# The q projections of the next head pair evicted by VectorE alone

**Profiler page.** How to read it: one execution, slowest core, us unless ns; L and a number is a source line. 1 busy time by engine, 2 the same in 40 slices (tenths; PEclk the granted TensorE clock), 3 DMA queues, 4 the chain that set the end, 5 groups by cost and what they waited for, 6 DMA issues and landing times.

```text
span 436.4 us, 10431 instructions; the slowest of 8 cores (431.1 to 436.4 us)
## 1 busy us (share of the span) xinstructions
PE 337.9 (77%) x3833; PEld 272.5 (62%) x3833; DVE 307.7 (71%) x810; ACT 289.0 (66%) x426; POOL 223.5 (51%) x187
## 2 busy tenths in 40 slices
PE   3776988888889888988556994175899997779593
PEld 2554666666667676767456984154776666668593
DVE  1577898968888979896812879845677777727542
ACT  2469899978989999998701436337677777617342
POOL 3008687885889998998950002004366666810000
PEclk9969899989999999998957998559899999959798
DMA  6324599998999999999995001072487978840000
GB/s 153 84 60 110 132 181 204 176 223 201 192 199 169 219 226 232 197 218 224 187 237 140 0 2 48 0 253 72 91 149 150 150 139 150 174 106 0 0 2 12
DMA packets 214386, 59.62 MB, mean 137 GB/s; under 512 B 203712, under 2 KB 212800, under 8 KB 214336
## 3 DMA queue, kind: packets, MB, share of 16 engines
q1 hardware_dynamic: 214336, 58.96, 69.8%
HBM read 8.48 MB, written 0.13 MB: 20 GB/s over the span
## 4 chain that ended last, share of the span: by engine, by line
PE 28%; ACT 21%; DVE 19%; issue 10%; DMA 10%; POOL 8%; SPq 2%; DVEq 0%; POOLq 0%; ACTq 0%
POOL hl_job L602 7%; DMA pT_job<-hl_job 7%; PE big L798 5%; ACT hl_two L993 4%; ACT probs L994 4%; ACT p_job L984 3%; ACT v_all L898 3%; DVE probs L1130 3%; DVE p_job L1116 3%; ACT hl_job L982 2%; DMA pT_two<-hl_two 2%; PE small L641 2%; PE big L641 2%; DVE v_all L1066 2%; DVE k_lo L1026 2%
## 5 line engine op out<-in xcount | busy, mean ns | idle before, releaser
L602 POOL TENSOR_TENSOR hl_job<-p_job,hl_job 128x128 f16<-128x128 f32 (+7 forms) x128 | 160.3, 1290 | 35.8 <-DVE hl_job L1250 21.3
L984 ACT ACTIVATE p_job<-p_job,neg_max 128x128 f32<-128x128 f32 (+7 forms) x128 | 92.1, 763 | 0.8 <-DVE neg_max L1116 0.8
L615 POOL TENSOR_TENSOR hl_two<-probs,hl_two 128x1024 f16<-128x1024 f32 (+1 forms) x32 | 52.6, 1652 | 63.8 <-DVE hl_two L1239 31.2
L805 PE MATMUL av<-v_all,pT_job 128*128 128x65 f16 x576 | 63.9, 199 | 14.5 <-DMA pT_job<-hl_job 13.8
L1116 DVE CUSTOM_DVE_ANT_0 p_job<-big,mask 128x1024 f32<-128x1024 f32 (+3 forms) x64 | 64.8, 1018 | 10.8 <-PE big L798 10.1
L805 PEld LDWEIGHTS av<-v_all,pT_job 128*128 128x128 f16 x576 | 54.9, 100 | 27.8 <-issue 25.7
L982 ACT ACTIVATE hl_job<-p_job,neg_max 128x1024 f16<-128x1024 f32 (+3 forms) x64 | 63.0, 984 | 8.9 <-DVE neg_max L1116 6.2
L806 PE MATMUL av<-v_all,pT_job 128*128 128x64 f16 x576 | 63.8, 200 | 0.0
L807 PE MATMUL av<-v_all,pT_job 128*128 128x65 f16 x576 | 63.6, 198 | 0.0
L807 PEld LDWEIGHTS av<-v_all,pT_job 128*128 128x128 f16 x576 | 55.8, 103 | 0.0
L806 PEld LDWEIGHTS av<-v_all,pT_job 128*128 128x128 f16 x576 | 55.5, 101 | 0.1
(11 more groups left out here) (380 smaller groups left out, 936.9 us busy)
## 6 DMA issues: line engine op xcount, KB each, us to landing
h_nat<-in_L_ffn_h_w SPq DMA_DIRECT2D x2, 1024.0 KB, 10.3
pT_job<-hl_job SPq DMA_TRANSPOSE x64, 4.9
w_qk<-in_L_attn_Wqkv_w SPq DMA_DIRECT2D x2, 512.0 KB, 4.4
w_nat<-in_L_ffn_w_w SPq DMA_DIRECT2D x3, 256.0 KB, 6.9
x_tok<-in_x SPq DMA_DIRECT2D x2, 256.0 KB, 4.2
w_qk<-in_L_attn_wq SPq DMA_DIRECT2D x8, 64.0 KB, 3.1
w_qk<-in_L_attn_wk SPq DMA_DIRECT2D x8, 64.0 KB, 4.0
w_vo<-in_L_attn_wv SPq DMA_DIRECT2D x1, 512.0 KB, 6.7
```

Source lines behind the costliest of these rows:

```text
L602: nc.gpsimd.tensor_tensor(hl_of(n, e)[:, WIDTH + columns.start:WIDTH + columns.stop], p_of(n, e)[:, columns], hl_of(n, e)[:, columns], ALU ...
L615: nc.gpsimd.tensor_tensor(part_of(h, m, 1), probs[:, h % 2, SLOT_KEYS[m]], part_of(h, m, 0), ALU.subtract).then_inc(pl_done, 1)
L805: mm(out, ph, v[:, 0:D + 1], start=start, stop=False)
L984: nc.scalar.activation(place, place, ACT.Exp, scale=-1.0, bias=bias).then_inc(exp_done, 1)
```

**Timings so far.**

| | us |
|---|---|
| time before, median of 3 runs (438.81 to 442.3) | 440.92 |
| profiled execution, its own time | 438.23 |
| its span, slowest core | 436.4 |
| TensorE matmul busy | 337.9 (77%) |
| VectorE busy | 307.7 (71%) |
| ScalarE busy | 289.0 (66%) |
| GpSimd busy | 223.5 (51%) |

**Reference program.**

```python
q, k, v = (proj(wq), proj(wk), proj(wv))            # x @ w.T, split in 16 heads
scores = jnp.einsum('bhqd,bhkd->bhqk', q, k) * scale
scores = jnp.where(causal, scores, -jnp.inf)
probs = jax.nn.softmax(scores, axis=-1)
out = jnp.einsum('bhqk,bhkd->bhqd', probs, v)
```

**Change tried.** The two q items of each of the pairs 1 to 7 are marked "D" instead of "AD": ScalarE skips them, and VectorE first copies the bank into the high part, waits for that copy by its own counter, and then subtracts. Pair 0, which is prepared before the rounds in the wide ring, and all k items stay as they were.

```diff
@@ def pair_items(p, ring):
     yield "item", "qkw", (p,), "AD", ring
-    for kind in "kq":
+    for kind, who in (("k", "AD"), ("q", "AD" if ring is WIDE_RING else "D")):
         for half in range(2):
-            yield "item", kind, (p, half), "AD", ring
+            yield "item", kind, (p, half), who, ring
@@ VectorE's item(), kind q or k
                     r = slice(half * BANK, (half + 1) * BANK)
-                    rest((q_lo if kind == "q" else k_lo)[p % 2][:, r], ps, (q_hi if kind == "q" else k_hi)[p % 2][:, r])
+                    hi = (q_hi if kind == "q" else k_hi)[p % 2][:, r]
+                    if "A" not in who:
+                        link(nc.vector.tensor_copy(hi, ps))
+                    rest((q_lo if kind == "q" else k_lo)[p % 2][:, r], ps, hi)
```

**Forecast.** No engine alone bounds the work; the wait ending last in the q round does, with VectorE's low parts on the path. About 6 us over 7 rounds, less about a third, gives 440.9 + 4 = 445 us, range 440 to 449.

**Effect.** Run time went up by 0.94%.

The changed kernel took 444.72 us (median of 9 runs), the kernel before 440.3 us beside it (9 runs); the ratio is 1.0094, 95% interval 1.0061 to 1.0128. The change costs 0.9%, about 4 us; the interval allows 2.7 to 5.6 us.

A forecast was written before the change was run, and what follows sets the result against it.

The forecast's parts named there:

- That VectorE and not the fuller ScalarE lies on the path: q round: VectorE's low parts of q are on the path; ScalarE, though the fuller engine, waits just behind VectorE.
- The idle 0.62 us: q round, after VectorE's first BIG negation: VectorE idles until TensorE fills the second q bank; the first copy partly fits there.
- two links behind the low parts: After VectorE's low parts at 118.62: second BIG negation releasing ScalarE's exponential at 119.53, and TensorE's LITTLE scores at 118.73.
- The size per round: VectorE from 116.60: four instructions and two waits take about 2.85 us against 2.02, 0.8 to 0.9 us later per q round.
- the 6 of the prediction: Delay of VectorE's low parts summed over 7 q rounds: about 6 us if nothing gives it back.
- The third given back: About a third of the 6 us returns through ScalarE's exponential about 1.1 us earlier and VectorE's vanished high-part waits.
- The way to the other side: ScalarE is the real limit; about half of 7 x 1.3 us returns, VectorE's copies fit idle time: about 437 us; no separate chance.

**Why the prediction was right.**

**The main cause.** In the q round of each pair TensorE's next scores (LITTLE, the short row tile) wait for VectorE to free the two PSUM banks of q. The copies lengthen that stretch of VectorE: the second negation of the long row tile (BIG) starts 3.55 us after the first instead of 2.90, in six rounds, and 3.52 instead of 2.07 in the first, 5.35 us in all. ScalarE's 7.2 us less work do not shorten these rounds, and the kernel takes 444.7 instead of 440.3 us. That position and not the number of copies counts is shown by two kernels with 7 copies each. With the first bank alone on VectorE the kernel took 441.01 us (1.0027 times the kernel before beside it), with 2.90 us from negation to negation: VectorE had waited 0.62 us anyway, for ScalarE to make just this copy. With the second bank alone it took 444.34 us (1.0112 times) and 3.52 us: before, ScalarE had made this copy while VectorE subtracted in the first bank.

**That VectorE and not the fuller ScalarE lies on the path** was right. In the changed kernel ScalarE waits 1.79 us for the second negation. Loaded with an idle copy in the old place it still waits 0.64 us, and on the median core each of the first seven pairs takes as long as without that load, to 0.2 us; the whole kernel took 444.12 us (1.0111 times the kernel before beside it, against 1.0094 without the load). But the reading that ScalarE waited just behind VectorE already in the kernel before was not so: in the round that was read it came free at 119.49, just when the maximum that it needs was ready, with no idle time. The 1.79 us of waiting came with the change.

**The idle 0.62 us** were read wrong. The prediction let VectorE wait there for TensorE to fill the second bank, and spoke apart from it of some rounds with a wait for ScalarE's high part, to be counted as given back. The 0.62 us are that wait: the first subtraction starts at 117.23, 0.10 us after ScalarE's copy of its bank ended (117.13), though the bank was full at 116.50. So the wait is there in six of the seven rounds, it does go away, and it is the same 0.62 us into which the first copy had already been put; the prediction used it twice.

**What hangs on VectorE.** The prediction named two links behind the low parts, the second BIG negation with ScalarE's exponentials, and the LITTLE scores that need the bank. It did not say which one binds. With the evictions moved behind that negation the exponentials came 2.67 us earlier and the banks 0.87 us later, and the kernel took 453.62 us (1.0315 times the kernel before beside it). So the bank binds, and earlier exponentials do not make up for a later bank. What they would cost if they alone came later, no run here tells.

**The size per round** was a little off. In the prediction it was the copy priced at 0.65 us with two waits, a stretch of 2.85 us where 2.02 had been, and 0.8 to 0.9 us more in each of 7 rounds. The copy shows 0.68 to 0.69 us in the profile, but an instruction that does not need the one before it starts 0.61 us after that one (94.28 to 94.89), and the subtraction that needs the copy 0.72 us after it (93.56 to 94.28), so the stretch is 2.68 us and the round 0.65 us longer. The Trainium skill (Perfetto Trace Analysis, Optimizing Scalar/DVE Operations) says that the end part of a VectorE instruction's profiled time overlaps with the next instruction; the trace agrees, with 0.61 us from start to start for 0.69 shown. The first q round, which the sum took like the others, has no idle time before the q work and cost 1.45 us. The two misses meet: 5.35 us in all against the 6 of the prediction.

**The third given back** is not shown, in size or in reason. The prediction let ScalarE's earlier exponentials and the vanished wait for the high part pay it; the kernel with the idle copy on ScalarE shows that the first pays nothing in these rounds, and the second was already in the price of the first copy. The measured cost, 2.7 to 5.6 us by the interval, leaves room for all of the 5.35 us. If a part did not arrive, it went in the later pairs: in one profiled execution each, pairs 4 and 5 got 0.6 us longer instead of 1.3, the last pair with the work behind it 1.4 us shorter, and all rounds of the first layer's heads together 3.8 us longer. There TensorE waits for the DMA that turns the probabilities, and those waits were shorter (the median core 12.0 us before and 8.6 after, between 50 and 225 us), as would be if a later consumer met the same transfer; that they take up the difference is not shown. So the forecast of 4 us hit the measured 4 partly by luck: a round priced a little too high, a first round priced too low, and a discount without a cause behind it.

**The way to the other side** asked that ScalarE were the limit, and gave 437 us. It did not come: the time did not follow ScalarE's load in either direction. Even less work on VectorE than before made nothing faster: without the subtraction each later q round was 0.70 us shorter, and the kernel still took 440.54 us (ratio 1.0024, interval 0.9983 to 1.0066), with 14.3 us of waits for the turned probabilities on the median core instead of 12.0.

The Trainium skill (TensorEngine Tiling (Array Packing), PSUM Bottleneck) advises to use both ScalarE and VectorE to empty PSUM. The kernels here agree: with the high parts of q on ScalarE and the low parts on VectorE the time was 440.3 us, with both on VectorE 444.7.

**What to carry to other kernels.**

Where one engine copies out of PSUM and another subtracts, look at which of them frees the bank and what waits for that bank; moving work from the fullest engine onto it can cost its full time even if its share of busy time is lower. Before an instruction is moved, ask what the engine that gets it is doing while the other one executes it now. The first copy was free in six rounds of seven, because VectorE had stood idle for 0.62 us until ScalarE had made it; the second cost 0.62 us in those six, because ScalarE had made it beside work of VectorE. Do not take the engine named at a wait for its cause when two events end within 0.1 us: look in the program for what the instruction needs. A gain or loss found in one round may not reach the total where a transfer is waited for later: 0.70 us less in each of six rounds changed the time by nothing that could be measured. So check the waits for DMA before the rounds are multiplied.

**What the runs showed of the hardware.**

A longer wait of TensorE can cost more than itself. In the changed kernel TensorE sat idle for 1.1 to 1.4 us in each q round after the first, and the granted clock stayed at 1.00 behind 47 of these 48 waits (6 rounds on 8 cores); the one fall came where 0.60 us of waiting for a DMA followed 1.39 us. With the evictions moved behind the second BIG negation it had no matmul for 2.2 us, and the clock fell to 0.50 (1.2 GHz instead of 2.4) for over 3 us at 33 of the 48 waits, on core 6 from 75 to 78 us. A BIG group of four score matmuls then took 0.84 us instead of 0.51 to 0.53, which VectorE met as an idle 1.44 us. That is how a delay of 0.87 us a pair grew to about 2.3; in pairs 2 to 4, the cores whose clock stayed up took only 0.8 to 0.9 us longer. The Trainium skill (TensorE: Matmul & The Clock Gate, Part 1: The HAM clock gate) describes this fall to 1.2 GHz after idle time; the trace agrees in its two levels.

A plain copy of 128x512 f32 out of PSUM takes VectorE as long as the subtraction of the same bank with a second operand from SBUF: 0.68 us against 0.69. By the Trainium skill (VectorE: DVE Perf Modes, the TRN2 errata) an estimate for such a copy is (120 + 512) / 0.96 GHz = 0.66 us; the trace has 0.68 shown, and 0.61 from the start of such a copy to the next instruction that does not need it, in the kernel without the low parts.
